# Order of the score blocks within a row group: (e, t) in place of (t, e)

**Profiler page.** The page is one execution under the profiler, slowest core; times in us unless marked ns, Lnnn a source line. Parts: engine busy times, 40 slices in busy tenths (PEclk is TensorE's granted clock), DMA queues, the critical chain, the costliest instruction groups (busy, mean ns, idle before and its releaser), DMA issues.

```text
span 2028.9 us, 61464 instructions
## 1 busy us (share of the span) xinstructions
PE 1885.1 (93%) x23882; PEld 1613.2 (80%) x23882; DVE 1473.9 (73%) x2584; ACT 1292.7 (64%) x2751; POOL 570.2 (28%) x973
## 2 busy tenths in 40 slices
PE   4589999999999999999999999999999999999986
PEld 3467888888888888888888888888888888888865
DVE  1357777777777777778777777777777777777652
ACT  0246666676666666677666766676667666666643
POOL 0123233323223223232333333323332323223210
PEclk9789999999999999999999999999999999999978
DMA  6233333333333333333333333333333333332210
GB/s 202 76 91 100 90 103 103 97 99 107 98 90 103 97 90 104 108 100 95 104 103 100 99 104 100 101 101 105 98 100 103 106 98 97 98 108 83 77 42 24
DMA packets 282750, 198.04 MB, mean 98 GB/s; under 512 B 49888, under 2 KB 266144, under 8 KB 282336
## 3 DMA queue, kind: packets, MB, share of 16 engines
q1 hardware_dynamic: 270176, 168.92, 29.9%
q0 software_dynamic: 12288, 25.19, 3.4%
HBM read 61.10 MB, written 11.80 MB: 36 GB/s over the span
## 4 chain that ended last, share of the span: by engine, by line
PE 86%; DMA 5%; issue 4%; DVE 2%; ACT 1%; SPq 1%; POOL 0%; ACTq 0%; DVEq 0%; POOLq 0%
PE ps_y L742 19%; PE ps_y L822 12%; PE ps_y L832 11%; PE ps_x L769 10%; PE ps_y L806 9%; PE ps_y L757 7%; PE ps_y L750 7%; PE ps_x L727 6%; DMA qp<-q 3%; PE ps_y L793 2%; PE ps_y L779 1%; DVE nm L593 1%; PE ps_x L688 1%; SPq L327 1%; PE ps_y L787 1%
## 5 line engine op out<-in xcount | busy, mean ns | idle before, releaser
L593 DVE TENSOR_REDUCE nm<-ps_x 128x16 f32<-128x2048 f32 x192 | 440.2, 2293 | 131.9 <-PE ps_x L727 131.1
L499 ACT ACTIVATE prob<-ps_x 128x1024 f32<-128x1024 f32 x384 | 372.5, 1022 | 208.2 <-PE ps_x L769 208.2
L585 DVE RECIPROCAL rsum<-o_sum 128x256 f32<-128x256 f32 x192 | 334.6, 1743 | 19.7 <-DMA o_sum<-att 19.7
L431 POOL DMA_DIRECT2D o_sum<-att x192 | 111.0, 578 | 735.3 <-ACT o_sum L509 711.6
L491 ACT ACTIVATE q<-ps_y,cols 128x128 f32<-128x128 f32 x384 | 120.4, 365 | 278.9 <-PE ps_y L742 278.9
L822 PE MATMUL ps_y<-mlpT,w_fc 128*128 128x128 f32 x2048 | 264.6, 284 | 0.9 <-ACT mlpT L452 0.9
L822 PEld LDWEIGHTS ps_y<-mlpT,w_fc 128*128 128x128 f32 x2048 | 247.2, 198 | 9.3 <-ACT mlpT L452 1.3
L769 PEld LDWEIGHTS ps_x<-qp,kp 17*128 17x128 f32 x6144 | 194.2, 191 | 73.9 <-issue 73.8
L832 PE MATMUL ps_y<-w_fc,hT 128*128 128x256 f32 x1024 | 248.0, 386 | 1.9 <-ACT hT L517 1.5
L769 PE MATMUL ps_x<-qp,kp 17*128 17x128 f32 x6144 | 231.2, 288 | 9.9 <-DMA qp<-max_scratch 5.9
L742 PE MATMUL ps_y<-xT,w_q 128*128 128x128 f32 x1536 | 230.1, 295 | 3.2 <-ACT cT L452 2.3
(11 more groups left out here) (78 smaller groups left out, 2821.6 us busy)
## 6 DMA issues: line engine op xcount, KB each, us to landing
gate<-gates_scratch SPq DMA_DIRECT2D x64, 512.0 KB, 3.8
qp<-q SPq DMA_DIRECT2D x192, 128.0 KB, 2.3
kp<-k SPq DMA_DIRECT2D x192, 128.0 KB, 2.3
o_sum<-att POOLq DMA_DIRECT2D x384, 64.0 KB, 2.3
qp<-q SPq DMA_DIRECT2D x192, 112.0 KB, 2.4
kp<-k SPq DMA_DIRECT2D x192, 112.0 KB, 2.4
x_in<-in_x SPq DMA_DIRECT2D x64, 128.0 KB, 2.2
c_in<-in_ctx SPq DMA_DIRECT2D x64, 128.0 KB, 2.4
```

Of the source, the lines that this page charges most:

```text
L499: nc.scalar.activation(prob[:, :, 2 * t:2 * t + 2, :], x_of[:, :, 2 * t:2 * t + 2, :], ACT.Exp, scale=SCALE).then_inc(done[l], 1)
L585: nc.vector.reciprocal(flat(rsum[:, :, :]), o_and_sum[:, 1, :]).then_inc(sum_inverted[l], 1)
L593: nc.vector.tensor_reduce(nm[slot % 2][:, 0:H].rearrange("p (c g) -> p g c", g=G), x_of, AX.X, ALU.max, negate=True).then_inc(max_done[l], 1)
```

**Old kernel.**

- median of 3 runs: 2034.54 us (2021.0 to 2037.22)
- profiled execution, its own time: 2031.06 us
- span of the profile: 2028.9 us
- mean granted TensorE clock: 0.971
- PE busy: 1885.1 us (93%)
- DVE busy: 1473.9 us (73%)
- ACT busy: 1292.7 us (64%)
- DMA packets of all queues: 282750, of which 266144 under 2 KB
- chain that ended last: PE 86%, DMA 5%, issue 4%, DVE 2%

**Reference program.**

```python
def _attend(q, k, v):
    attn = jnp.einsum('bhnd,bhsd->bhns', q, k) * SCALE
    attn = jax.nn.softmax(attn, axis=-1)
    o = jnp.einsum('bhns,bhsd->bhnd', attn, v)
    B, _, N, _ = q.shape
    return o.transpose(0, 2, 1, 3).reshape(B, N, D)
...
xm = _ln(x) * (1.0 + sc_sa) + sh_sa
...
x = x + g_sa * x_sa
...
h = jax.nn.gelu(xm @ fc1_w + fc1_b, approximate=True)
x_ff = h @ fc2_w + fc2_b
x = x + g_ff * x_ff
```

**Modification.** A block of the padded tiles, of the scores and of the probabilities is now numbered 2e + t instead of 2t + e. The pad copies write blocks 0 and 1 (e = 0) or 2 and 3 (e = 1), each a run of 1 KB in a partition, instead of every other block of 512 B. The two halves of the exponentials and the loop of the attention matmuls follow the new order; each half still covers two blocks of every row group. Nothing else changes.

```diff
             def pad_q(slot, n, l):
...
                 dst, src = qp[l], q32[slot % 2]
-                sp.dma_start(dst[:, 0:C4:2, :].bitcast(F32), src[:, :, :]).then_inc(q_padded[l], 16)
-                sp.dma_start(dst[0:P - HD, 1:C4:2, :].bitcast(F32), src[HD:P, :, :]).then_inc(q_padded[l], 16)
+                sp.dma_start(dst[:, 0:KT, :].bitcast(F32), src[:, :, :]).then_inc(q_padded[l], 16)
+                sp.dma_start(dst[0:P - HD, KT:C4, :].bitcast(F32), src[HD:P, :, :]).then_inc(q_padded[l], 16)
 
             def pad_k(slot, n, l):
...
                 dst, src = kp[l], k32[slot % 2]
-                sp.dma_start(dst[:, 0:C4:2, :].bitcast(F32), src[:, :, :]).then_inc(k_padded[l], 16)
-                sp.dma_start(dst[0:P - HD, 1:C4:2, :].bitcast(F32), src[HD:P, :, :]).then_inc(k_padded[l], 16)
+                sp.dma_start(dst[:, 0:KT, :].bitcast(F32), src[:, :, :]).then_inc(k_padded[l], 16)
+                sp.dma_start(dst[0:P - HD, KT:C4, :].bitcast(F32), src[HD:P, :, :]).then_inc(k_padded[l], 16)
...
-                for t, done in ((0, exp_a_done), (1, exp_b_done)):
-                    nc.scalar.activation(prob[:, :, 2 * t:2 * t + 2, :], x_of[:, :, 2 * t:2 * t + 2, :], ACT.Exp,
+                for e, done in ((0, exp_a_done), (1, exp_b_done)):
+                    nc.scalar.activation(prob[:, :, 2 * e:2 * e + 2, :], x_of[:, :, 2 * e:2 * e + 2, :], ACT.Exp,
                                          scale=SCALE).then_inc(done[l], 1)
...
-                for t, done in ((0, exp_a_done), (1, exp_b_done)):
+                for e, done in ((0, exp_a_done), (1, exp_b_done)):
                     pe.wait_ge(done[l], n + 1)
-                    for e in range(2):
+                    for t in range(KT):
                         for g in range(G):
                             c0 = e * D + t * P
                             last_op = nc.tensor.matmul(Y1[32 * g:32 * g + 32, c0:c0 + P], flat(v[l][:, 8 * t + 2 * g + e, :, :]),
-                                                       prob[:, g, 2 * t + e, :], start=True, stop=True)
+                                                       prob[:, g, 2 * e + t, :], start=True, stop=True)
```

**Estimate beforehand.** The prediction took TensorE to bound the kernel, 93% of the span busy; 0.4 us from issues and 0.2 us from the landing, 64 times, made 38 us saved and a forecast of 1998 us, range 1966 to 2032 us.

**Effect.** Run time went down by 1.2%.

| | before | after |
|---|---|---|
| median | 2030.36 us (4 runs, 2021.0 to 2037.22) | 2005.57 us (4 runs, 2001.35 to 2009.97) |
| ratio, 95% interval | | 0.9881 [0.9832, 0.9931] |
| profiled execution, its own time | 2031.06 us | 2005.15 us |
| span of the profile | 2028.9 us | 2003.1 us |

What follows compares the result with a forecast made beforehand.

Steps and rivals of the forecast that it cites:

- What bounds, and where: TensorE bounds, 93% of the span busy; the change acts on its 72.3 us idle ahead of the first score matmuls.
- The cause: The four pad transfers move the same bytes in 1 KB runs instead of 512 B, with half as many pieces.
- The three issues ahead of the last: Pad issues on the queue engine, 0.64 us each, once 1.25: 0.1 to 0.15 us less each, 0.4 us together.
- the landing 0.2 us: Last pad transfer of k, 2.4 us from issue to landing: estimated 0.2 us shorter.
- 0.6 us, 64 times, is 38 us of wait: Wait ahead of the scores: 0.6 us of a 1.13 us gap saved in each of 64 batch rows, 38 us.
- the whole 72.3 us: TensorE's idle time ahead of a block's first score matmuls, taken as 1.13 us for each of 64 batch rows.
- the long issue of 1.25 us: A pad issue holding the queue engine 1.25 us once, against 0.64 us otherwise; counted as part of each pad issue's cost.
- the matmuls keep their shapes and counts: Matmuls, ScalarE and VectorE work were said to stay unchanged in shapes and counts; only issue and landing terms should shrink.

**Why the prediction was right in the time, and where its sum was off.**

**What bounds, and where: right.** The prediction said that TensorE bounds the kernel and that the change acts only on its wait for the pad transfers ahead of the scores, in the short slot of every three, the one without MLP matmuls. TensorE's idle time ahead of the scores fell from 72.3 to 58.0 us: from 60.0 to 47.7 us in the 64 short slots, from 12.3 to 10.3 us in all others, nearly all of it in the first three batch rows and the last. In all 64 short slots before, and in the 54 after that still wait over 0.15 us, the scores start 0.09 us behind the landing of the last pad of k, so that pad releases them.

**The cause: right.** The time fell from 2030.36 to 2005.57 us (0.9881, interval 0.9832 to 0.9931) because the pads move one 1 KB piece for each partition instead of two of 512 B. With the new block order but pieces still of 512 B the kernel took 2032.13 us (0.9989, interval 0.9969 to 1.0008, of before), so the order of exponentials and matmuls gives nothing. With only k in 1 KB runs it took 2017.83 us, with only q 2025.30 us, and the two gains add up to the whole.

**The terms: both right in kind, too large.** The three issues ahead of the last were to save 0.4 us and the landing 0.2 us. In a short slot with no long issue the last issue starts 1.87 us after the first, 2.15 us before, so 0.28 us were saved, and the landing fell from 2.4 to 2.3 us: 0.4 us in all instead of 0.6. The landing is counted from the start of the issue, and about half of its 0.1 us is the last issue itself, now 0.05 us shorter; from the end of that issue to the landing 1.73 us passed in the median before and 1.70 us after. So nearly all of what an undisturbed slot gained is in the four issues, and little in the transfer.

**The step that failed: 0.6 us, 64 times, is 38 us of wait.** Measured are 14.3 us. The gap was mis-sized first: the whole 72.3 us were shared out over the 64 short slots as 1.13 us each, but only 60.0 us lie there. Before the change a short slot waited 0.94 us in the mean and 0.76 us in the median, and one that nothing disturbed 0.55 us, less than the 0.6 us that was to be saved. Besides that and the smaller terms, two disturbances of the pads took much of the gain back, both in the trace before. First, the long issue of 1.25 us that the prediction read as a cost of the pad itself is something else: a pad issue that begins while a 16 KB packet of the instruction queue is under way, or just before one, ended about 0.4 us after that packet (the first pad of q excepted). All 41 long issues before and all 60 after have one beside them, and with TensorE's program shifted by 128 instructions, half a packet, they moved to other batch rows, and the waits with them: short slots that lost their long issue waited 0.43 us instead of 1.05 us, those that got one 0.93 us instead of 0.34 us. Of the short slots of batch rows 4 to 59, 17 had one before and waited 1.15 us on average, 23 have one after and wait 1.06 us: little is gained there, and there are more of them. Why there are more is open. Second, in most odd rows an 8 KB packet of another instruction queue (14) runs beside the pads of k. Slots with it but no long issue waited 0.86 us before and 0.66 us after, those with neither 0.55 and 0.22 us. Here is such a slot of the kernel after in its timeline, and then the DMA view of its window from 1452.4 to 1453.4 us:

```profile
1449.99 0.53 SPq L327 DMA_DIRECT2D qp<-q  x1
...
1451.86 0.59 SPq L335 DMA_DIRECT2D kp<-k  x1
...
1454.78 0.67 PE L727 MATMUL ps_x<-kp,qp 16*128 16x128 f32 x16 [0.68 <-issue]
```
```profile
q14 instruction: 1, 0.01, 4.3%
...
kp<-k SPq DMA_DIRECT2D x1, 112.0 KB, 2.8
```

The issues are as short as in a slot without a wait, but the last pad lands after 2.8 us instead of 2.3. That this packet causes it is argued from the trace; no run moved it alone.

**The term that was missing: the clock.** The prediction said that the matmuls keep their shapes and counts, and took their time as given. But TensorE's busy time fell by 13.4 us, about as much as its wait ahead of the scores. The mean granted clock rose from 0.971 to 0.976; 1 - 0.971 of 2028.9 us is 58.8 us and 1 - 0.976 of 2003.1 us is 48.1 us, so 10.7 us less of full speed were lost. The stretches at the lower clock add up to 116.1 us before and 95.7 us after; only 17.1 and 6.8 us of them lie in the steady part, batch rows 4 to 59, the rest where the pipeline fills and drains. The trace before shows how a wait can cost twice (timeline, TensorE):

```profile
646.28 1.02 PE L727 MATMUL ps_x<-kp,qp 16*128 16x128 f32 x16 [1.76 <-DMA qp<-q]
647.23 2.07 PE L742 MATMUL ps_y<-xT,w_q 128*128 128x128 f32 x8
...
659.94 0.67 PE L727 MATMUL ps_x<-kp,qp 16*128 16x128 f32 x16
660.54 1.16 PE L742 MATMUL ps_y<-xT,w_q 128*128 128x128 f32 x8
```

After a wait of 1.76 us the clock fell from its full level of 2.4 GHz to 1.2 GHz: eight matmuls that took 1.16 us in the next slot took 2.07 us. The windows view of before around it (busy us of each engine, granted clock, DMA share, GB/s) has the mean clock at 0.91:

```profile
630.00:670.00 40.00, 38.24 (x449) 32.59 (x451) 28.01 (x51) 24.94 (x51) 10.17 (x17) 0.91 0.32 89
```

Few waits do this: in the steady part TensorE stood idle for over 0.5 us at a time 56 times before and 41 times after, and its clock fell 4 times and twice. Over the profiled executions, more wait goes with a lower clock: 84.1 us of wait and 0.965 with 256 B pieces, 72.8 us and 0.967 with 512 B in the new order, 72.3 us and 0.971 before, 58.0 us and 0.976 with 1 KB. It is not the luck of one profile: 29 runs of the kernel before had a clock of 0.966 to 0.974, 0.969 in the mean, and the four of the kernel after 0.974 to 0.976. By which waits the clock is lost while the pipeline fills and drains was not taken apart.

So 2005.57 us lies inside the predicted 1966 to 2032 us because the direction and the path were right; that it also lies near 1998 us is partly luck, as a wait term that was too large by 24 us met a clock term of 11 to 13 us that the sum didn't have. (38 us off the 2034.54 us that the prediction started from is 1996.5 us, not quite 1998.)

**What to carry to other kernels.**

Where a compute engine waits for the last of several small transfers that one queue issues in turn, count the issues as well as the landing: a layout with one contiguous run in each partition on both sides made each of four issues 0.05 to 0.13 us cheaper, and what follows the last issue 0.03 us. Don't share a total wait out evenly: look at the wait of single slots, as an undisturbed one waited 0.55 us where the total gave 1.13 us. A wait of a bound TensorE can cost more than its own length, as the clock fell behind some of them; add what the matmuls after it lose. And before a long issue is blamed on its own transfer, look at what other queues move beside it.

**What the runs showed of the hardware.**

An issue on the sync engine did not follow the number of pieces: with two or four pieces in a partition it took 0.66, 0.66, 0.64 and 0.64 us for the four pads, with one piece 0.53, 0.59, 0.54 and 0.59 us. With only one of q and k in one piece, the issues of the other, still in two pieces, took 0.67 to 0.69 us. What in the description of the transfer makes the difference was not taken apart.

In the packet records a packet of the sync queue took 18 ns with 256 B, 27 ns with 512 B and 46 ns with 1 KB in the median, so 1 KB costs 72, 54 or 46 ns by the size of its pieces; that is a small part of a landing of 2.3 us. The Trainium skill, page "DMA: Bandwidth & Descriptors", section "Why small descriptors are slow (HBM only)", says that transfers within SBUF don't suffer the penalty of small descriptors. The runs here show one, though a small one: with 256 B pieces in place of 512 B ones the four pads landed 0.1 to 0.5 us later in the median and the kernel took 2052.87 us, 1.0% more than before. The 0.5 us, of the first pad of k, is not the pieces alone: with 512 B pieces that pad landed after 2.3 us in the kernel before and after 2.7 us in the one with only q in 1 KB runs.

Instruction loading is not free beside such a queue: 194 packets of 16 KB in a run, about one in 10 us, took about 1.1 us each, and a pad issue that began beside one took up to 1.7 us more than its median. The Trainium skill, page "Runtime: NRT & Kernel Launch", section "Instruction fetch mechanics", has the stream refilled in blocks of 16 KiB (256 instructions), at a cost that is "mostly hidden". The block size agrees with the runs: 256 more TensorE instructions gave 195 packet records and left the long issues in place, 128 moved them. The cost is not hidden from a DMA issue that begins beside such a block: short slots that lost their long issue when the blocks were moved waited 0.43 us ahead of the scores instead of 1.05 us.
